# A fused eight-core transformer block: projections into two banks, and a new order of work in both attentions

### What does this kernel compute?

```python
x = x + attn_a(layernorm(x))   # 16 heads of 16, groups of 32 tokens, causal in the group;
                               # half of the heads work on tokens rolled by 16
x = x + ffn(layernorm(x))      # 8 experts, 256 wide, silu(gate) * up, router weights;
                               # experts 0 and 1 have low-rank additions
x = x + attn_b(layernorm(x))   # rotary, 16 query and 4 key heads, window 64, 16 meta tokens
x = x + ffn(layernorm(x))      # the same weights
# x: [2, 2048, 256] f32
```

### What was edited?

Attention A projects into two accumulators in turn; the second takes the two banks in which x was transposed, so projection 1 waits for all transposed tiles. The second set's transposes stand behind the first projection, and both later runs of `spin` are gone. The scores of the next tile stand ahead of the moves, and VectorE transposes the probabilities ahead of normalising the tile before. Weight pieces are loaded one to a transfer. The router's ranks and weights stand one step later each. The early tiles' copies of attention B stand one step later. Tiles 3 and 4 of attention B get statistics of their own, and the transposes and projection of tile 4 stand behind the scores of unit 2.

```diff
--- before.py
+++ after.py
@@ -449,7 +449,7 @@
     def act_save_qkv(self, i):
-        act, qkv_ps, PAIRS, RING = self.nc.scalar, self.qkv_ps, self.PAIRS, self.RING
+        act, qkv_ps, PAIRS, RING = self.nc.scalar, self.qkv_ps[i % 2], self.PAIRS, self.RING
         act.wait_ge(self.qkv_ready, i + 1)
@@ -592,15 +592,15 @@
         pe = self.nc.tensor
-        if i == self.SETS[1][0] - 1:
+        if i == 1:
...
             pe.wait_ge(self.pad_set, 1)
-        if i >= 1:
-            pe.wait_ge(self.qkv_saved, i)
+        if i >= 2:
+            pe.wait_ge(self.qkv_saved, i - 1)
         for s in range(2):
-            o = self.qkv_ps[:, s, 0:QKV_A]
+            o = self.qkv_ps[i % 2][:, s, 0:QKV_A]
             a = i * P + s * SHIFT
@@ -664,14 +664,12 @@
         sp, io = self.nc.sync, self.io
-        for n in range(LOADS):
-            first, a = ORDER_OF_PIECES[n * PER_LOAD], self.staged(n * PER_LOAD)
-            if n >= STAGED:
-                sp.wait_ge(self.done, (n - STAGED + 1) * PER_LOAD)
-            sp.dma_start(self.stage[:, a:a + PER_LOAD, :],
-                         io["pieces"][first:first + PER_LOAD].rearrange("n p f -> p n f")).then_inc(self.loaded[n], 16)
-            if n == 1:
+        for n in range(PIECES):
+            if n >= STAGED * PER_LOAD:
+                sp.wait_ge(self.done, n - STAGED * PER_LOAD + 1)
+            sp.dma_start(self.stage[:, self.staged(n), :], io["pieces"][ORDER_OF_PIECES[n]]).then_inc(self.loaded[n // PER_LOAD], 16)
+            if n == 2 * PER_LOAD - 1:
                 sp.dma_start(self.lowA[:], io["lowA"]).then_inc(self.low_in, 16)
@@ -696,7 +694,7 @@
         if n % PER_LOAD == 0:
-            dve.wait_ge(self.loaded[n // PER_LOAD], 16)
+            dve.wait_ge(self.loaded[n // PER_LOAD], 16 * PER_LOAD)
         dve.tensor_tensor(at, at, self.banks[m % DC][:], ALU.add).then_inc(self.low_added, 1)
@@ -705,7 +703,7 @@
         elif n % PER_LOAD == 0:
-            act.wait_ge(self.loaded[n // PER_LOAD], 16)
+            act.wait_ge(self.loaded[n // PER_LOAD], 16 * PER_LOAD)
         act.copy(self.keep["w_hi"][:, p, :], self.stage[:, self.staged(n), :]).then_inc(self.hi_done, 1)
@@ -954,7 +952,7 @@
-        dve.wait_ge(self.rstd_done, 1 if i < ROUTER_TILES else 2)
+        dve.wait_ge(self.rstd_done, 1 if i < ROUTER_TILES else 2 + i - ROUTER_TILES)
         if i >= ROUTER_TILES:
@@ -1381,9 +1379,9 @@
-        qkv, s0, s1, att0, att1, amisc0, amisc1 = psum(nc, [
-            ("a_qkv", [P, 2, 512]), ("a_s0", [P, 512]), ("a_s1", [P, 512]), ("a_att0", [P, 512]), ("a_att1", [P, 512]),
-            ("a_misc0", [P, 512]), ("a_misc1", [P, 512])])
+        qkv0, s0, s1, att0, att1, qkv1 = psum(nc, [
+            ("a_qkv0", [P, 2, 512]), ("a_s0", [P, 512]), ("a_s1", [P, 512]), ("a_att0", [P, 512]), ("a_att1", [P, 512]),
+            ("a_qkv1", [P, 2, 512])])
         gate0, gate1, up0, up1, out0, out1, misc0, misc1 = psum(nc, [
@@ -1393,7 +1391,7 @@
         a_area, p_area = Area(nc, area.at, SBUF_TO), Area(nc, area.at, SBUF_TO)
-        a = AttentionA(nc, sem, keep, a_area, Area(nc, m_at, m_to), (qkv, [s0, s1], [att0, att1], [amisc0, amisc1]), io)
+        a = AttentionA(nc, sem, keep, a_area, Area(nc, m_at, m_to), ([qkv0, qkv1], [s0, s1], [att0, att1], [qkv1[:, c, :] for c in range(DC)]), io)
         proj = ProjectionB(nc, sem, keep, p_area, (misc1, late, mix))
@@ -1465,22 +1463,22 @@
                 at.pool_split_lo(3)
-                proj.pool_scale(1, LATE)
+                proj.pool_scale(1, LATE[0:1])
+                proj.pool_scale(2, LATE[1:2])
                 at.pool_normalize(0)
                 proj.pool_sin(LATE_A)
+                proj.pool_lo(LATE_A)
+                at.pool_split_lo(4)
                 for u in range(NU):
...
                     if u == 0:
-                        proj.pool_lo(LATE_A)
-                        at.pool_split_lo(4)
                         proj.pool_sin(LATE_B)
+                        at.pool_split_lo(5)
                     if u == 1:
-                        at.pool_split_lo(5)
-                    if u == 2:
                         proj.pool_lo(LATE_B)
                         at.pool_split_lo(6)
-                    if u == 3:
+                    if u == 2:
                         at.pool_split_lo(7)
@@ -1501,14 +1499,13 @@
                         a.act_save_qkv(i + 2)
-                    else:
-                        a.act_exps(i + 1)
-                    for n in a.split_pieces(i):
-                        pieces.act_hi(n)
-                    if i + 2 < TILES:
-                        a.act_exps(i + 1)
+                        for n in a.split_pieces(i):
+                            pieces.act_hi(n)
+                    a.act_exps(i + 1)
                 x1.act_hi(0)
                 x1.act_hi(1)
+                for n in a.split_pieces(TILES - 2):
+                    pieces.act_hi(n)
@@ -1538,20 +1535,19 @@
                     for i in EARLY:
-                        if s == 3 + 2 * i:
+                        if s == 4 + 2 * i:
                             proj.act_xT(i)
-                        if s == 7 + 2 * i:
+                        if s == 8 + 2 * i:
                             proj.act_hi(i)
-                        if s == 8 + 2 * i:
+                        if s == 9 + 2 * i:
                             proj.act_kT(i)
-                    if s == 9:
+                    if s == 10:
                         at.act_split_hi(0)
-                    if s == 10:
+                    if s == 11:
                         at.act_split_hi(1)
-                    if s == 11:
+                    if s == 12:
                         at.act_meta(0)
                         at.act_window(0)
-                    if s == 12:
                         at.act_save_qT(0)
@@ -1566,33 +1562,33 @@
                 at.act_window(3)
+                proj.act_xT(LATE_A)
+                at.act_save_qT(3)
                 at.act_exps(1)
-                proj.act_xT(LATE_A)
-                proj.act_xT(LATE_B)
                 for u in range(NU):
                     if u == 0:
-                        at.act_save_qT(3)
+                        proj.act_xT(LATE_B)
                         at.act_save_pT(0)
+                        proj.act_hi(LATE_A)
+                        at.act_split_hi(4)
                         at.act_exps(2)
                     if u == 1:
-                        proj.act_hi(LATE_A)
-                        at.act_split_hi(4)
-                        at.act_save_pT(1)
                         proj.act_kT(LATE_A)
...
                         at.act_save_qT(4)
+                        at.act_save_pT(1)
+                        at.act_split_hi(5)
                         at.act_exps(3)
-                        at.act_split_hi(5)
                         at.act_window(5)
                     if u == 2:
+                        proj.act_hi(LATE_B)
+                        at.act_split_hi(6)
                         at.act_save_qT(5)
                         at.act_save_pT(2)
-                        proj.act_hi(LATE_B)
-                        at.act_split_hi(6)
                         at.act_exps(4)
+                    if u == 3:
                         proj.act_kT(LATE_B)
                         at.act_window(6)
-                    if u == 3:
                         at.act_save_qT(6)
@@ -1638,38 +1634,39 @@
                 a.dve_statistics(0)
-                a.dve_statistics(1)
                 a.dve_bias_lo()
                 a.dve_normalize(0)
+                a.dve_statistics(1)
                 a.dve_normalize(1)
...
                 a.dve_router_weights()
-                for i in range(TILES - 1):
+                for i in range(TILES - 2):
+                    a.dve_transpose_p(i)
                     if i >= 1:
                         a.dve_normalize_values(i - 1)
-                    a.dve_transpose_p(i)
-                    if i == TILES - 2:
+                    a.dve_subtract_max(i + 1)
+                    a.dve_transpose_qk(i + 2)
+                    if i >= 1:
                         a.dve_add_values(i - 1)
...
                         x1.dve_statistics(i - 1)
-                    a.dve_subtract_max(i + 1)
-                    if i + 2 < TILES:
-                        a.dve_transpose_qk(i + 2)
-                    if 1 <= i < TILES - 2:
-                        a.dve_add_values(i - 1)
-                        dve.wait_ge(a.x_added, i)
-                        x1.dve_statistics(i - 1)
+                a.dve_transpose_p(TILES - 2)
+                a.dve_normalize_values(TILES - 3)
                 x1.dve_normalize(0)
+                a.dve_add_values(TILES - 3)
+                dve.wait_ge(a.x_added, TILES - 2)
+                x1.dve_statistics(2)
+                a.dve_subtract_max(TILES - 1)
                 x1.dve_normalize(1)
...
                 x1.dve_lo(0)
+                x1.dve_lo(1)
                 a.dve_add_values(TILES - 2)
-                x1.dve_lo(1)
```

(68 more changed lines are left out.)

### What does the profiler show before the change?

How to read it: one execution, slowest core, us unless ns; L and a number is a source line. 1 busy time by engine, 2 the same in 40 slices (tenths; PEclk the granted TensorE clock), 3 DMA queues, 4 the chain that set the end, 5 groups by cost and what they waited for, 6 DMA issues and landing times.

```text
span 300.7 us, 7191 instructions; the slowest of 8 cores (296.5 to 300.7 us)
## 1 busy us (share of the span) xinstructions
PE 262.7 (87%) x2843; PEld 229.1 (76%) x2843; DVE 188.3 (63%) x482; ACT 117.9 (39%) x277; POOL 74.3 (25%) x112
## 2 busy tenths in 40 slices
PE   8589985797999999979999487677797999999994
PEld 3246764686999999869999355566597999999993
DVE  3514577728586758774675939647837766865653
ACT  3214550523344533233455622646452334333331
POOL 1400584501435700011362127445500100000000
PEclk9789997668999999999999869779999999999999
DMA  6980244050000020000021000200000000010001
GB/s 181 269 293 4 81 139 107 13 185 2 0 2 1 11 68 0 2 0 4 1 45 27 0 0 2 53 2 0 2 2 1 2 1 2 0 37 0 3 0 36
DMA packets 8441, 11.89 MB, mean 40 GB/s; under 512 B 1174, under 2 KB 4535, under 8 KB 8408
## 3 DMA queue, kind: packets, MB, share of 16 engines
q1 hardware_dynamic: 7644, 11.22, 12.1%
q10 hardware_dynamic: 764, 0.23, 0.5%
HBM read 10.00 MB, written 0.52 MB: 35 GB/s over the span
## 4 chain that ended last, share of the span: by engine, by line
PE 73%; DVE 16%; issue 4%; DMA 2%; ACT 2%; POOL 1%; DVEq 0%; SPq 0%; ACTq 0%
PE f_out L756 17%; PE f_gate L756 16%; PE f_up L756 15%; PE a_qkv L607 4%; DMA x<-in_x 2%; PE a_s L622 2%; PE b_yT L1326 2%; DVE at_sums L1234 1%; PE a_att L647 1%; PE b_wo L1342 1%; PE f_misc L995 1%; DVE at_probs L1223 1%; PE b_pT L1303 1%; PE b_s L1290 1%; DVE at_neg_max L1213 1%
## 5 line engine op out<-in xcount | busy, mean ns | idle before, releaser
L818 ACT CAST f_mid_hi<-f_mid 128x256 fp32r<-128x256 f32 (+1 forms) x64 | 27.3, 426 | 73.6 <-DVE f_mid L828 73.6
L756 PE MATMUL f_out<-w_hi,f_mid_hi 128*128 128x256 f32 x144 | 42.0, 292 | 5.7 <-DVE f_mid_lo L834 5.0
L828 DVE TENSOR_TENSOR f_mid<-f_up,f_silu 128x256 f32<-128x256 f32 (+1 forms) x64 | 28.6, 447 | 27.7 <-ACT f_silu L810 21.8
L834 DVE TENSOR_TENSOR f_mid_lo<-f_mid,f_mid_hi 128x256 fp32r<-128x256 f32 (+1 forms) x64 | 28.9, 451 | 26.7 <-ACT f_mid_hi L818 26.4
L714 POOL TENSOR_TENSOR w_lo<-stage,w_hi 128x512 fp32r<-128x512 f32 x24 | 30.7, 1302 | 53.9 <-ACT w_hi L709 53.9
L756 PE MATMUL f_out<-w_lo,f_mid_hi 128*128 128x256 f32 x144 | 41.0, 285 | 0.0
L756 PE MATMUL f_out<-w_hi,f_mid_lo 128*128 128x256 f32 x144 | 41.0, 284 | 0.0
L810 ACT ACTIVATE f_silu<-f_gate 128x256 f32<-128x256 f32 (+1 forms) x64 | 25.9, 404 | 33.1 <-PE f_gate L756 32.9
L848 DVE SCALAR_TENSOR_TENSOR x<-f_out,w_fin,x 128x256 f32<-128x256 f32 x72 | 33.7, 477 | 1.3 <-issue 0.8
L756 PEld LDWEIGHTS f_out<-w_hi,f_mid_hi 128*128 128x128 f32 x144 | 27.6, 192 | 7.2 <-issue 5.1
L756 PEld LDWEIGHTS f_out<-w_hi,f_mid_lo 128*128 128x128 f32 x144 | 27.7, 192 | 0.0
(11 more groups left out here) (187 smaller groups left out, 613.3 us busy)
## 6 DMA issues: line engine op xcount, KB each, us to landing
stage<-in_pieces SPq DMA_DIRECT2D x8, 768.0 KB, 9.1
aa_wa<-in_wa SPq DMA_DIRECT2D x1, 768.0 KB, 8.8
out<-x SPq DMA_DIRECT2D x4, 128.0 KB, 1.7
x<-in_x SPq DMA_DIRECT2D x1, 384.0 KB, 4.8
lowA<-in_lowA SPq DMA_DIRECT2D x1, 384.0 KB, 12.9
lowB<-in_lowB SPq DMA_DIRECT2D x1, 384.0 KB, 14.7
pb_w<-in_wb SPq DMA_DIRECT2D x1, 384.0 KB, 3.1
at_vw<-pb_v SPq DMA_DIRECT2D x4, 96.0 KB, 2.6
```

What stands on the lines that cost most here:

```text
L756: ins = pe.matmul(out_ap, a, b, start=(n == 1), stop=(n == 3 * len(pairs)))
L818: act.copy(f.mid_hi[s % MIDS][:, cols], f.mid[s % 2][:, cols]).then_inc(f.hi_done, 1)
L828: dve.tensor_tensor(f.mid[s % 2][:, cols], f.up_ps[s % 2][:, cols], f.silu[s % 2][:, cols], ALU.mult).then_inc(f.mid_done, 1)
L834: dve.tensor_tensor(f.mid_lo[s % MIDS][:, cols], f.mid[s % 2][:, cols], f.mid_hi[s % MIDS][:, cols].bitcast(F32), ALU.subtract).then_inc(f ...
```

### How long did it take before?

| | |
|---|---|
| time, median of 3 | 301.21 us (300.87 to 302.44) |
| the profiled execution | 302.56 us, span 300.7 us |
| TensorE busy | 262.7 us, 87% |
| VectorE busy | 188.3 us, 63% |
| ScalarE busy | 117.9 us, 39% |
| GpSimd busy | 74.3 us, 25% |
| chain that ended last | TensorE 73%, VectorE 16%, issue 4%, DMA 2%, ScalarE 2%, GpSimd 1% |

### Did it help?

The edit saved 4.5% of the run time.

The kernel after took 290.45 us (median of four, 286.91 to 309.91), the kernel before 301.82 us beside it; the ratio is 0.955 (95% interval 0.946 to 0.964), a gain of 13.6 us. The forecast was 296.6 us, 292.8 to 300.4: the direction was right, the size less than half.

What follows compares the result with a forecast made beforehand. Expert stages were taken as TensorE-bound and unchanged, VectorE as nearly full in both attentions. 301.2 - 2 - 1.5 - 1.5 - 1 = 295.2 us, raised to 296.6 us for returning waits; range 292.8 to 300.4.

Steps and rivals of the forecast that it cites:

- attention B was counted at 1 us: Second attention: tile 4 transposed behind the next scores fills TensorE idle time, VectorE keeps its work; 1 us gained.
- 5.3 us of waiting for normalised tiles: Second attention: TensorE idles 5.3 us for normalised tiles and 3.1 us for the keys' remainders; basis of the 1 us.
- the way to 303 us: Both attentions: without spins and with a new TensorE gap, clock falls longer, late tile held up; 303 us, slower 0.08.
- at most half a microsecond: First attention, 44 to 48 us: perhaps another half microsecond from the clock, beside 1 us for the new order.
- The credited move: Second attention: tile 4 transposed behind the next scores, where TensorE idles; counted at 1 us.
- 2 for the start: First attention: first projection starts behind the first transposes, without second transposes or spins; moved work partly displaced, 2 us gained.
- 1.5 for the zeros and the second accumulator: First attention: second spin (0.97 us) goes, second bank removes the 1.2 us wait for tile 0's copy; together 1.5 us.
- 1.5 for the gap and its clock: First attention, 44 to 48 us, TensorE little busy: probabilities' transposes ahead, moves behind; 1 us, perhaps another half from clock.
- The single-piece loads, counted at 0: Whole kernel: single-piece loads, like the router parts, lie on no chain; 0 us gained.
- The discount: Both attentions: VectorE, nearly full, keeps its work, so part of the gain returns as waits; 295.2 raised to 296.6 us.

Runs made afterwards that it cites:

- The start alone: Kernel before with second statistics behind first normalising, second transposes behind first projection, no zeros ahead of it, one accumulator as before; ratio 0.995, 1.5 us less.

### Why the prediction had the direction and not the size

**Main cause.** Attention B gave 8.8 of the 12.7 us by which the spans shrank (57 to 48 us from its first scores to the next gate, medians of eight cores), attention A 3.8 us. In attention B VectorE's work stayed at 40 us, and its wait for scores fell from 13.7 to 3.6 us (core 3). With the new order of tiles 3 and 4 alone the old kernel gained 6.9 us (ratio 0.977, 0.969 to 0.986). About half of attention B's 9 us is the shorter chain to the scores that this order makes, and about half is the granted clock of TensorE, which stood at 1.2 GHz for 13.7 us of the stretch before and for 3.4 us after. Two measurements show it: with the old order and 20 matmuls on zeros in TensorE's idle time the low time fell to 3.4 us and the stretch from 56.8 to 52.6 us, on all eight cores; the new order at the old low time of 13.7 us took 52.5 us, on the one core that had it.

**The failed step: attention B was counted at 1 us.** The forecast argued that VectorE keeps its work and was busy 8.43 of the 10 us from 180 to 190, so that little could be had. The first half held, 40.5 us of work before and 40.0 us after. The second was one window taken for the stage: over 58 us VectorE worked 40.5 us, and its own list of waits, which was not read for this stage, had 13.7 us of waiting for scores. The change cut these by 10.1 us, so the term of 1 us should have been about 9. The Trainium skill, Perfetto Trace Analysis, section Optimization Strategy, says to choose the engine to optimise for, to find its gaps within the regime of interest, and to ask which semaphore ends them. In this case's trace that list, taken for VectorE, names the loss in one line.

The forecast also read TensorE's waits too broadly. Of its 5.3 us of waiting for normalised tiles only 3.2 us lie in attention B, for tile 3; the other 2.2 us lie in the expert stage ahead of it, near 130 us. And this wait was worth little: with the statistics of tiles 3 and 4 joined again TensorE waited the same 3.2 us, and the kernel took 0.958 of the time before.

**The clock was used only as a threat.** The forecast named a lower clock as the way to 303 us and gave its return at most half a microsecond, in attention A. Yet the trace before, on core 2, held the granted clock at 0.63 and 0.68 in the five-microsecond stretches from 170 to 180 us (columns: window, its us, then TensorE, its weight loads, VectorE, ScalarE, GpSimd busy, then the clock), and tile 3's projection took 2.56 us there against 1.29 us for an early tile's at full clock:

```profile
170.00:175.00 5.00, 2.87 (x7) 1.78 (x8) 3.05 (x7) 1.82 (x4) 1.84 (x2) 0.63 0.00 0
175.00:180.00 5.00, 4.45 (x24) 2.69 (x22) 2.14 (x5) 1.10 (x2) 0.00 (x0) 0.68 0.00 0
```

```profile
134.47 1.29 PE f_misc L995 x4
...
173.48 2.56 PE b_wo L995 x4
```

Shorter waits of TensorE gave the clock back. The price can be read from the cores of the new kernel, which run the same instructions and differ in low time: 46.6 us with no low time, 49.5 us with 6.8 us of it, 0.43 us per microsecond. The Trainium skill, TensorE: Matmul & The Clock Gate, section Terms, puts the penalty at the throttled time multiplied by one minus the granted share, which is half of it at 1.2 of 2.4 GHz. The new order comes near that, at 0.43. The old order does so only on the whole: from 3.4 to 13.7 us low it lost 4.2 us, 0.41 us per microsecond, but all of it up to 10.2 us low (52.6 us, in the kernel with the zeros, then 57.0 us on one core) and nothing beyond (56.8 us at 13.7). Why is open.

**The credited move was not the carrier.** The forecast tied the gain of attention B to tile 4 standing behind the next scores. Only tile 4's transposes moved there; the diff leaves its projection where it was. With these transposes put back ahead of the scores, the scores came 5 us later and the kernel still took 0.962 of the time before, against 0.955 with the intervals overlapping. Of the parts put back one at a time only tile 4's key work cost something that shows (ratio 0.970, 0.964 to 0.976): with only its rotation, its splits and its key transposes put back, TensorE waited 2.0 us for the keys and 1.9 us for the queries, VectorE 8.7 us for scores, the clock stood low for 10.2 us, and 4.5 of the 13.6 us were gone. At equal low time this was 1.3 us of the stretch, and the rest was the clock. Tile 3's rotation and splits, put back late alone, left the kernel at 0.958, as did the joined statistics, which is no difference from 0.955 within the intervals; tile 3's late work together with tile 4's early transposes cost half of the gain (0.979).

**Attention A was about right.** Counted were 5 us (2 for the start, 1.5 for the zeros and the second accumulator, 1.5 for the gap and its clock). All of the new attention A alone gave 5.0 us (ratio 0.983, 0.973 to 0.993), and in the kernel after the first gate came 3.8 us earlier. The start alone, which let the first projection begin 3.5 us earlier, gave 1.5 us (ratio 0.995, 0.992 to 0.998): 2.5 us of the lead were gone at the second projection. The second accumulator and the new orders together gave the rest, about 3.5 us; they were not parted. The single-piece loads, counted at 0, are not needed for the gain: without them the first gate stood at 53.6 us, and in the six kernels with them at 52.9 to 54.7 us.

**The discount had the wrong sign.** For waits that would come back on VectorE the forecast went from 295.2 up to 296.6 us. VectorE's waits in attention B fell instead, by 10.1 us.

**Still open.** The router parts and the early tiles' copies, one step later each, were not run alone; the expert stages changed by 0.4 us at most, so little can hang on them. The transposes of unit 3's queries, which now stand ahead of tile 3's projection, were never put back alone; TensorE's wait of 2.0 us for transposed queries before is gone after. Low times fall at different places of the stretch, and one of the two ways of parting clock and order rests on one core, so the 4.5 us on each side are good to some half a microsecond, by estimate from the table's spread of up to 0.8 us. Each stretch comes from one profiled execution of its kernel.

### What carries over to other kernels?

Before sizing a new order, list what each well-filled engine waits for over the whole stage, not its busy share in one window: here VectorE had 13.7 us of such waits, and the change took 10.1 us of them. Then ask what the gaps do to TensorE's clock: in the new order each microsecond of low clock cost 0.43 us, and half of what attention B gained was the clock that came back once the waits were short. Put parts back singly and in pairs, since a delay that a chain absorbs alone may cost much together with another.

### What did the runs show of the hardware?

Twenty matmuls on zeros, which compute nothing, in two places where TensorE stood idle in attention B, took 4.0 us off the old kernel (ratio 0.987, 0.982 to 0.991). The clock fell without one long gap: on core 0 before it fell at 189.9 us, and the longest idle time of TensorE in the ten microseconds ahead of that was 2.0 us; it was busy 3.53 and 2.73 us of the two stretches of 5 us from 180 to 190.

One VectorE operation took eight times its usual time while GpSimd worked. On core 0 before, in the timeline of VectorE and then of GpSimd, the keys' rotation took 1.70 us while GpSimd normalised probabilities, and 0.21 us for the next tile:

```profile
180.57 1.70 DVE L1040 TENSOR_TENSOR pb_k_rot<-pb_by_cos,pb_by_sin 128x64 f32<-128x64 f32 x1
...
191.24 0.21 DVE L1040 TENSOR_TENSOR pb_k_rot<-pb_by_cos,pb_by_sin 128x64 f32<-128x64 f32 x1
```

```profile
180.43 1.76 POOL L1151 TENSOR_TENSOR at_probs<-at_probs,at_r_sum 128x896 f32<-128x896 f32 x1 [0.28 <-DVE at_r_sum L1239]
```

It ends when GpSimd's operation ends, 0.1 us apart. The Trainium skill, SBUF — State Buffer, section SBUF: two separate sides, describes an exclusive lock on a shared pair of ports between a VectorE operation with two SBUF inputs and a GpSimd operation that reads SBUF; these rows agree. The kernel after meets it at another operation, the multiply by the cosines, which takes 1.38 instead of 0.49 us on its core 0, so the lost time fell only from 1.5 to 0.9 us.
